# Attention's last round takes the next FFN's work one tile at a time, and attention's query weights are loaded while expert rows are scattered

**Profile.** One profiled execution on the slowest core, in us unless ns is written; L12 is line 12 of the kernel. 1 busy time (PEld: TensorE's weight loads), 2 busy tenths in 40 slices (PEclk: granted clock), 3 DMA queues, 4 the chain that ended last, 5 costly groups with the idle time before them and its releaser, 6 DMA issues. The chain is left out here.

```text
span 1042.0 us, 21990 instructions
## 1 busy us (share of the span) xinstructions
PE 977.8 (94%) x6711; PEld 895.7 (86%) x6711; DVE 686.4 (66%) x1969; ACT 602.3 (58%) x1502; POOL 389.9 (37%) x427
## 2 busy tenths in 40 slices
PE   8997999988999999999999999999989799899996
PEld 7887998887899898989899989989978788799885
DVE  7853544877776776677676766766777655545365
ACT  4234764366666657657647657666677542567531
POOL 3873653763511233211513112412132465223274
PEclk9997999999999999999999999999999799899998
DMA  9327573332011111101111110111111122365334
GB/s 321 133 102 243 162 203 100 87 98 79 25 38 42 42 42 41 61 1 41 47 35 61 40 42 0 61 41 41 39 59 31 24 76 72 90 208 164 115 106 137
DMA packets 81566, 87.30 MB, mean 84 GB/s; under 512 B 15008, under 2 KB 66896, under 8 KB 81488
## 3 DMA queue, kind: packets, MB, share of 16 engines
q1 hardware_dynamic: 64848, 59.17, 18.3%
q0 software_dynamic: 6144, 16.79, 5.1%
q10 hardware_dynamic: 10496, 10.49, 2.9%
HBM read 43.43 MB, written 26.21 MB: 67 GB/s over the span
## 5 line engine op out<-in xcount | busy, mean ns | idle before, releaser
L1514 POOL TENSOR_SCALAR at_weights<-at_weights,at_rsum 128x128 f32<-128x128 f32 (+1 forms) x128 | 96.3, 764 | 414.3 <-DVE at_rsum L1776 414.3
L1647 ACT ACTIVATE at_weights<-at_weights,at_neg_max 128x128 f32<-128x128 f32 (+1 forms) x256 | 113.9, 450 | 10.7 <-DVE at_neg_max L1769 9.7
L1780 DVE SCALAR_TENSOR_TENSOR at_headT_lo<-ps,at_bias,at_headT_hi 128x512 fp32r<-128x512 f32 x64 | 48.1, 751 | 86.2 <-ACT at_headT_hi L1685 86.2
L483 ACT ACTIVATE f_silu<-ps 128x512 f32<-128x512 f32 (+1 forms) x48 | 28.6, 596 | 115.4 <-PE ps L127 115.2
L681 POOL DMA_INDIRECT f_gathered<-expert_out,f_gather_ix_all x64 | 69.2, 1081 | 36.8 <-issue 19.1
L125 PE MATMUL ps<-at_weightsT_hi,at_v_hi 128*128 128x256 f32 (+1 forms) x256 | 70.9, 277 | 9.3 <-DVE at_weightsT_lo L143 8.4
L125 PE MATMUL ps<-xT_hi,at_wq_hi 128*128 (+1 forms) x256 | 73.1, 285 | 6.5 <-DVE at_k L1780 3.8
L1642 ACT ACTIVATE at_weightsT_hi<-ps 128x384 fp32r<-128x384 f32 x128 | 55.8, 489 | 38.9 <-PE ps L2046 36.5
L635 POOL DMA_INDIRECT expert_in<-f_xn,f_scatter_ix x64 | 65.5, 1023 | 27.1 <-issue 18.9
L981 DVE TENSOR_TENSOR f_prod<-f_silu,ps 128x320 f32<-128x320 f32 x64 | 31.3, 489 | 66.5 <-PE ps L127 40.5
L498 DVE TENSOR_TENSOR f_prod<-f_silu,ps 128x512 f32<-128x512 f32 (+1 forms) x48 | 33.0, 687 | 61.8 <-PE ps L127 42.0
(11 more groups left out here) (206 smaller groups left out, 3532.2 us busy)
## 6 DMA issues: line engine op xcount, KB each, us to landing
f_ex_rows<-expert_in SPq DMA_DIRECT2D x16, 640.0 KB, 4.4
expert_out<-f_ex_out ACTq DMA_DIRECT2D x16, 640.0 KB, 4.6
at_xT_pair_hi<-xT_hi SPq DMA_DIRECT2D x16, 512.0 KB, 3.1
at_xT_pair_lo<-xT_lo SPq DMA_DIRECT2D x16, 512.0 KB, 3.8
expert_in<-zeros SPq DMA_DIRECT2D x2, 2560.0 KB, 21.5
f_raw_wu<-in_L_ffn_w_up_gate SPq DMA_DIRECT2D x32, 128.0 KB, 3.0
x<-in_L_attn_x SPq DMA_DIRECT2D x4, 512.0 KB, 8.4
f_raw_wd<-in_L_ffn_w_down SPq DMA_DIRECT2D x16, 128.0 KB, 2.1
```

Of the source, the lines that this page charges most:

```text
L483: nc.scalar.activation(SG[0:m, q % 2, :], bank(2 * (q % 2), p=m), ACT.Silu).then_inc(s_sg, 1)
L1514: nc.gpsimd.tensor_scalar(PR[:, u, 0, cols], PR[:, u, 0, cols], RS[:, u, 0, t:t + 1], None, ALU.mult).then_inc(s_norm[0], 1)
L1647: nc.scalar.activation(PR[:, u, b, cols], PR[:, u, b, cols], ACT.Exp, bias=NM[:, u, b, t:t + 1], scale=-1.0, accum_out=SUM[:, b, t:t + 1]) ...
L1780: nc.vector.scalar_tensor_tensor(out=lo, in0=bank(b), scalar=bias, in1=hi.bitcast(F32), op0=ALU.add, op1=ALU.subtract).then_inc(s_pr_lo, 1)
```

**Timings so far.**

- median of 3: 1043.2 us (1042.7 to 1044.42)
- profiled execution: 1043.77 us, span 1042.0 us
- mean granted TensorE clock: 0.978

**Reference program.**

```python
x = x + 0.5 * ffn(layernorm(x))
x = x + attention(layernorm(x))      # 8 sequences of 256 rows, 16 heads of 128, causal
x = x + 0.5 * ffn(layernorm(x))

def ffn(x):                          # E = 8 experts, K = 2 per row, I = 176, J = 704
    logits = x @ router
    topk_logits, sel = top_k(logits, 2);  cw = softmax(topk_logits)
    pos_all = cumsum(one_hot(sel)) - one_hot(sel)     # a row's place within its expert
    C = ceil(T * K / E * 1.25)                        # 640 places in each expert
    buf[e, place] = x[row]                            # scatter; beyond C a row is dropped
    gate, up = split(buf @ w_up_gate);  out = (silu(gate) * up) @ w_down
    y = cw * gather(out)
    return y + (silu(x @ Wg) * (x @ Wu)) @ shared_w_down
```

**Modification.** Attention's last round gets one extra projection tile in each of six steps instead of one or two in five. The work of chunk 1's router (logits, choice, places) leaves the round and stands after it, with PSUM places of its own. On VectorE the pieces are smaller and are called ahead of the keys, ahead of the head or at the end of a step, and layer norm's statistics of chunk 1 are split over two steps. ScalarE and GpSimd take the splitting of shared weights in single pieces. On SyncE the query weights of attention are loaded ahead of the wait for the scatters, and its key, bias and output-bias loads come after the loads of the second expert. The computed values are the same.

```diff
@@ -550,10 +557,11 @@
         for z in range(2):
             sp.dma_start(raw_dn[z * LO:z * LO + JR, JF, :], w["shared_w_down"][JF * P:J, :]).then_inc(s_wd_raw, 16)
 
-    def sync_first_expert(sp):
+    def sync_first_expert(sp, while_scattered):
         sp.wait_ge(s_ex_pad, 2)
         load_up(sp, 0)
         load_down(sp, 0)
+        while_scattered(sp)
         for c in range(NCH):
             sp.wait_ge(s_scat[c], 16 * TOP_K * CT)
         load_rows(sp, 0)
...
@@ -576,7 +584,6 @@
             sp.dma_start(xbuf[z * half * P:(z + 1) * half * P, :].rearrange("(p r) d -> p r d", p=P),
                          C.zeros[:, None, :].broadcast_to([P, half, D])).then_inc(s_fill, 16)
         load_x(3)
-        sync_first_expert(sp)
 
     def load_up(sp, e):
...
@@ -592,8 +599,8 @@
     def load_rows(sp, e):
         sp.dma_start(XE[:], xbuf[bass.ds(e * CAP, CAP), :].rearrange("(s p) d -> p s d", p=P)).then_inc(s_xe, 16)
 
...
@@ -602,6 +609,11 @@
             sp.wait_ge(s_ewd_hi, e + 1)
             sp.wait_ge(s_ewd_lo, e + 1)
             load_down(sp, e + 1)
+
+        next_expert(0)
+        after_second(sp)
+        with sp.Fori(1, E - 1) as e:
+            next_expert(e)
 
     def sync_out(sp):
...
@@ -1328,7 +1346,7 @@
     QR = HD // CHUNK
     assert NPR % 2 == 0 and NW == 2 and NQ == 2 * QR
 
-    EXTRA = {2: 2, 3: 1, 4: 2, 5: 2, 7: 1}
+    EXTRA = {1: 1, 2: 1, 3: 1, 5: 1, 6: 1, 7: 1}
 
     def extras(d, u):
         return sum(n for s, n in EXTRA.items() if s < u) if isinstance(d, int) and d == NR - 1 else 0
...
@@ -1362,8 +1380,8 @@
     def last_head():
         return extra_tile(SL - 1) + EXTRA[SL - 1]
 
-    TURNED, LOGITS, POSITIONS = {0: (2, 0), 1: (4, 0)}, {0: (3, 0), 1: (5, 0)}, {0: (5, 1), 1: (7, 0)}
-    LGAT, POAT = 7 * CHUNK, 7 * CHUNK + P
+    TURNED, LOGITS, POSITIONS = {0: (1, 2), 1: (5, 7)}, {0: 3}, {0: 6}
+    LGAT, POAT = (PB * CHUNK, (PB + 1) * CHUNK, (PB + 1) * CHUNK), (PB + 1) * CHUNK + P
     at_of = lambda m: bank_of(m) * CHUNK
...
@@ -1397,10 +1415,12 @@
         for to, at in ((XV.hi, XT.hi), (XV.lo, XT.lo)):
             sp.dma_start(to[:].bitcast(F32), at[:, :, cols].bitcast(F32)).then_inc(s_xv, 16)
 
-    def sync_early(sp):
+    def sync_queries(sp):
         for r in range(QR):
             sp.dma_start(RQ[:, r, :, :], io["L0_attn_Wq"][:, q_quarter(r)]
                          .rearrange("(k p) n -> p k n", p=P)).then_inc(s_wq_in, 16)
+
+    def sync_early(sp):
         for j in range(HG):
             load_k(sp, 0, j)
...
@@ -1479,19 +1499,21 @@
             then.pool_up_lo(pool, KD * g + k, g, k)
 
     def pool_then_6(pool):
+        pool.wait_ge(then.s_carry, 1)
+        then.pool_up_lo(pool, 5, 2, 1)
+        pool.wait_ge(s_pr, value_tile(NR - 1, 1, CT - 1) + 1)
+        then.pool_pads(pool)
+
+    def pool_then_7(pool):
+        then.pool_scatter(pool, 0, range(2))
+        then.ln.root_and_shift(nc.gpsimd, C, 2)
         for j in range(3):
             then.pool_down_lo(pool, j, slice(2 * j, 2 * j + 2))
-        pool.wait_ge(s_pr, value_tile(NR - 1, 1, CT - 1) + 1)
-        then.pool_pads(pool)
-
-    def pool_then_7(pool):
-        then.ln.root_and_shift(nc.gpsimd, C, 2)
-        then.pool_scatter(pool, 0, range(3))
-
-    pool_then = {0: lambda pool: then.ln.root_and_shift(nc.gpsimd, C, 0),
-                 1: lambda pool: then.ln.root_and_shift(nc.gpsimd, C, 1),
-                 2: lambda pool: pool_then_up(pool, 0), 3: lambda pool: pool_then_up(pool, 1),
-                 5: lambda pool: pool_then_up(pool, 2), 6: pool_then_6, 7: pool_then_7}
+
+    pool_then = {0: lambda pool: then.ln.root_and_shift(nc.gpsimd, C, 0), 2: lambda pool: pool_then_up(pool, 0),
+                 3: lambda pool: (then.pool_up_lo(pool, 2, 1, 0), then.ln.root_and_shift(nc.gpsimd, C, 1)),
+                 4: lambda pool: then.pool_up_lo(pool, 3, 1, 1), 5: lambda pool: then.pool_up_lo(pool, 4, 2, 0),
+                 6: pool_then_6, 7: pool_then_7}
 
     def pool_main(pool):
         def split_k(g, j):
...
@@ -1567,7 +1589,7 @@
         group(NG - 1, False, True)
 
     def pool_rest_of_then(pool):
-        then.pool_scatter(pool, 0, range(3, TOP_K * CT))
+        then.pool_scatter(pool, 0, range(2, TOP_K * CT))
         then.pool_scatter(pool, 1, range(CT))
         then.ln.root_and_shift(nc.gpsimd, C, 3)
...
         act.nop(nofuse=True).then_inc(s_pr_hi, 1)
 
-    def act_then_up(act, g):
-        for k in range(KD):
-            then.act_up_hi(act, g, k)
+    def act_then_up(act, pieces):
+        for i in pieces:
+            then.act_up_hi(act, i // KD, i % KD)
 
     def act_then_1(act):
+        act_turned(act, 0, 0)
+        act_then_up(act, (0,))
+
+    def act_then_2(act):
+        act_turned(act, 0, 1)
+        act_then_up(act, (1,))
+
+    def act_then_3(act):
+        act_pass(act, LOGITS[0])
+        act_then_up(act, (2,))
+
+    def act_then_5(act):
+        act_turned(act, 1, 0)
+        act_then_up(act, (4,))
+
+    def act_then_6(act):
+        act_pass(act, POSITIONS[0])
+        act_then_up(act, (5,))
+
+    def act_then_7(act):
+        act_turned(act, 1, 1)
+        for j in range(3):
+            then.act_down_hi(act, slice(2 * j, 2 * j + 2))
+
+    def act_open_and_rows(act):
         act.wait_ge(s_cleared, 1)
         then.act_open(act)
         then.ln.normalise_act(nc, act, X, 0)
-        act_then_up(act, 0)
-
-    def act_then_2(act):
-        act_turned(act, 0)
-        act_then_up(act, 1)
-
-    def act_then_3(act):
-        act_pass(act, LOGITS[0])
-        then.ln.normalise_act(nc, act, X, 1)
-
-    def act_then_4(act):
-        act_turned(act, 1)
-        act_then_up(act, 2)
-
-    def act_then_5(act):
-        act_pass(act, LOGITS[1])
-        act_pass(act, POSITIONS[0])
-        for j in range(3):
-            then.act_down_hi(act, slice(2 * j, 2 * j + 2))
-
-    def act_then_7(act):
-        act_pass(act, POSITIONS[1])
-        then.ln.normalise_act(nc, act, X, 2)
-
-    act_then = {1: act_then_1, 2: act_then_2, 3: act_then_3, 4: act_then_4, 5: act_then_5, 7: act_then_7}
+
+    act_then_head = {1: act_open_and_rows, 4: lambda act: then.ln.normalise_act(nc, act, X, 1)}
+    act_then = {1: act_then_1, 2: act_then_2, 3: act_then_3, 4: lambda act: act_then_up(act, (3,)), 5: act_then_5,
+                6: act_then_6, 7: act_then_7}
 
     act_between = {6: act_rows, 8: act_rows_and_split, 10: lambda act: ln.split_hi(nc, act, XT, ps, 1, LNB[1])}
 
...
@@ -1706,6 +1731,8 @@
                     norms(n, s % 2)
                 if s == SL - 1 and not last:
                     queries(d + 1)
+                if last and s in act_then_head:
+                    act_then_head[s](act)
                 if not (first and s == 0):
...
@@ -1729,6 +1756,7 @@
         m = last_head()
         head(m, bank_of(m), NH - 1, (HG - 1) % 2)
         then.act_slot(act, 1)
+        then.ln.normalise_act(nc, act, X, 2)
         act_turned_later(act, 2, 0)
...
@@ -1836,6 +1864,8 @@
                 sums(n, s % 2, 0)
                 if s % HG == 1:
                     values(d, s // HG, (3,))
+                if last and s in dve_then_keys:
+                    dve_then_keys[s](dve)
                 if not (last and s == SL - 1):
                     keys(key_tile(d, s, first), tile_bank(d, lambda d: key_tile(d, s, first)), head_of(d, s + 1))
                 sums(n, s % 2, 1)
@@ -1843,6 +1873,8 @@
                     queries(d + 1)
                 if s % HG == 1 and not (first and s == 1):
                     add_y(NW * d + s // HG - 1)
+                if last and s in dve_then_head:
+                    dve_then_head[s](dve)
                 if not (first and s == 0):
...
@@ -1864,76 +1896,77 @@
             round(d, False, False)
         round(NR - 1, False, True)
         weightsT(SL * NR - 1)
+        dve_turned(dve, 1, 1)
         then.dve_slot(dve, 0)
+        dve_later_rank(dve, 1)
         m = last_head()
         head(m, bank_of(m), NH - 1, (HG - 1) % 2)
         then.dve_slot(dve, 1)
         add_y(NW * NR - 1)
+        dve_later_slots(dve, 1)
         dve_turned_later(dve, 2, 0)
 
-    def dve_turned(dve, c):
-        for k in range(KD):
...
@@ -2118,27 +2151,28 @@
         pe.wait_ge(then.s_su_late, 3 * KD)
         then.pe_slot(pe, 0)
         m = last_head()
-        pe.wait_ge(s_pr_lo, extra_tile(SL - 1))
+        pe.wait_ge(s_pr_lo, extra_tile(SL - 1) + 1)
+        pe_later_logits(pe, 1)
         outputs(HG - 2, range(CT))
         head(n, HG - 1, m, bank_of(m))
         then.pe_slot(pe, 1)
         pe.wait_ge(s_pr_lo, m + 1)
+        then.pe_positions(pe, 1, POAT, then.s_pos)
         outputs(HG - 1, range(CT))
+        pe.wait_ge(then.s_rank, 7 + 2)
         pe_turned_later(pe, 2, 0)
 
-    def pe_extra(pe, tile):
-        m = extra_tile(*tile)
+    def pe_extra(pe, s):
+        m = extra_tile(s)
         pe.wait_ge(s_pr_lo, m - 1)
         return at_of(m)
 
-    def pe_turned(pe, c):
...
```

(175 more changed lines are left out.)

5 lines of the change are left out of this document (2 added, 3 removed).

**After the run.** Change in run time: -0.54%.

The changed kernel takes 1037.56 us in the median (1036.46 to 1038.44) against 1043.66 us for the kernel before, timed beside it: a ratio of 0.9946 with a 95% interval of 0.9933 to 0.9959. By the ratio it is faster by 5.6 us (4.3 to 7.0 us). The time lies within the range that was stated, 1026 to 1039 us, but the gain is less than half of the 11.5 us forecast. The profiled execution took 1038.44 us, with a span of 1036.5 us.

What follows compares the result with a forecast made beforehand. TensorE was taken to bound the kernel, so its idle time and the low clock behind it count. The terms 9.8 - 2.5 + 2.2 + 2 gave a gain of 11.5 us: 1031.7 us, range 1026 to 1039 us.

Steps and rivals of the forecast that it cites:

- The 2.5 us given back at the last head: Last round: chunk 1's choice and count, with a cast like that of 2.37 us, delay the last head; about 2.5 us lost.
- 6.5 less 2.5, 4.0 us: Last round's idle time: step 6's stop of 6.54 us taken out, about 2.5 us given back at the last head.
- The clock term: Last round, behind step 6's stop: granted clock 0.67 over ten microseconds would return to 1.00, gaining 3.3 us.
- the one on the first expert's rows in the first FFN: First FFN: rows loaded without query loads beside them land 2.2 us sooner, and 2 us of clock are kept.
- The rival of the prediction: Last round: VectorE work ahead of keys or head costs 1 us a step; about 1044 us, chance within 0.2% 0.06.

**Why the gain came, and why it was half of what was predicted.**

The forecast was a gain of 11.5 us; measured were 5.6 us.

**The main cause.** Before the change, VectorE counted chunk 1's choices and took chunk 2's moments at the end of step 6 of attention's last round, and TensorE stood still for 6.54 us until VectorE had the next weights ready. The change takes both pieces out of that place, and TensorE waits 0.63 us there. When VectorE was kept busy for 5.5 us at that point of the changed kernel, a stop of 5.78 us came back and the time went from 1037.56 to 1044.45 us, 0.17% above the kernel before. So by the medians the stop and the low clock behind it account for the whole gain of 5.6 us. In the trace of that run the round is 4.9 us longer, of the 6.2 us that the change took from it; another 0.76 us is that the stop was 6.54 us before. No run here shows a gain from the rest of the spreading.

**Of the 6.54 us, 2.7 us were not VectorE's own work.** This part was missed in the prediction, which counted the cast of 2.37 us as the cast's price and expected to pay one like it at the new place. The cast works on 8 numbers in each partition and takes 0.18 us at its new place; for chunk 0 it took 0.17 us in the kernel before too. In the kernel before chunk 1's cast ran into GpSimd, as the timeline of GpSimd and of VectorE shows:

```profile
819.38 3.79 POOL L143 TENSOR_TENSOR f_sh_down_lo<-f_raw_down,f_sh_down_hi 128x512 fp32r<-128x512 f32 x3
...
823.57 0.64 POOL L618 MEMSET f_ex_tail<- 128x640 f32 x1
```

```profile
820.65 0.75 DVE L1780 SCALAR_TENSOR_TENSOR at_headT_lo<-ps,at_bias,at_headT_hi 128x512 fp32r<-128x512 f32 x1 [1.71 <-ACT at_headT_hi L1685]
821.32 0.61 DVE L839 TENSOR_TENSOR f_gap<-f_top 128x4 f32<-128x4 f32 x1
...
824.26 0.17 DVE L844 TENSOR_SCALAR f_slot_base<-f_expert_of 128x8 f32<-128x8 f32 x1
```

GpSimd worked without a break from 819.38 to 824.21 us. The difference of the top values, on 4 numbers, took 0.61 us instead of 0.14, and the cast behind it ended only with GpSimd's last memset; the next instruction of VectorE starts at 824.26. With GpSimd's three subtractions moved to the next step and nothing else changed, its memsets ended at 818.37 us, ahead of the cast at 819.31 us; the cast took 0.16 us, the stop 3.88 us, and the kernel 1039.35 us against 1042.5 us. The change does not cut these three subtractions into single pieces, as it does for the other shared weights: it moves them together to the next step. The Trainium skill, page "SBUF — State Buffer", section "SBUF: two separate sides", calls the port pair that VectorE and GpSimd share "an **exclusive lock**, not a bandwidth split", which whichever starts first holds for its whole instruction; of VectorE's instructions it names those with two inputs in SBUF and those in a two-port mode. This trace agrees in that the two small VectorE instructions took 0.47 and 2.2 us longer beside GpSimd's. It also shows the cast held past the end of one GpSimd instruction, through the three memsets behind it. Not every VectorE instruction is held: the one that starts at 820.65 us, on 512 numbers in each partition and with one of its two tensors read from PSUM, took 0.75 us beside GpSimd, and 0.75 us as well with GpSimd idle.

**The 2.5 us given back at the last head were too large.** The prediction counted them because chunk 1's choice and count now stand ahead of that head on VectorE. The timeline of the changed kernel has no stop of TensorE over 0.5 us ahead of the last head's products; the next stop, 0.70 us for the residual stream x, was 0.88 us before. What the round paid instead are two new waits, 2.03 us for normalised rows from ScalarE and 1.33 us ahead of chunk 1's logits, while three older ones are gone:

```profile
778.00 0.38 PE L125 MATMUL ps<-at_weightsT_hi,at_v_hi 128*128 128x256 f32 x1 [1.40 <-DVE at_weightsT_lo L143]
...
781.28 0.66 PE L2140 MATMUL ps<-ident,f_xn 128*128 128x128 f32 x4 [1.23 <-DVE at_headT_lo L1780]
...
800.41 0.66 PE L2140 MATMUL ps<-ident,f_xn 128*128 128x128 f32 x4 [0.79 <-DVE at_v_lo L143]
```

All idle time of the round fell from 12.0 to 6.7 us, by 5.3 us, where 6.5 less 2.5, 4.0 us, had been forecast.

**The clock term was too large: 3.3 us forecast, 0.9 to 1.7 us found.** The prediction expected full clock behind the old stop. That stretch did run at 0.50 for nearly 7 us, which is a loss of about 3.3 us (window: length, TensorE busy, granted clock, DMA share, GB/s):

```profile
829.70:836.40 6.70, 6.64 (x38) 0.50 0.07 26
```

But the low clock comes in other places of this round too, also with TensorE never idle. In the kernel before it stands in 814 to 816 us, right behind chunk 1's router matmuls; in the changed kernel in 792 to 794 us and in 832 to 834 us, right behind the router matmuls of chunk 0 and of chunk 1. First the kernel before, then the changed one:

```profile
814.00:816.00 2.00, 2.00 (x9) 0.50 0.00 0
```

```profile
792.00:794.00 2.00, 2.00 (x8) 0.50 0.00 0
```

Where such a stretch falls differs between executions: with the stop put back, and with the load order put back, it came behind the wait of 2.04 us for normalised rows, in 774 to 776 us, and not behind chunk 0's router matmuls. Summed over windows of 2 us (busy time by the missing share of the clock, an estimate), the low clock cost about 5.2 us in the old round and 3.4 us in the new one, 1.7 us less; the busy time of the same 665 matmuls went from 94.89 to 94.00 us, 0.9 us less. Why the two differ is open. The prediction took the clock of one stretch as lost by the stop and set nothing against it.

**The step that failed outright is the one on the first expert's rows in the first FFN, 4.2 us.** The prediction said that the query loads beside them made the first rows land in 6.7 us instead of 4.5 us, and that ahead of them they would save 2.2 us of waiting and 2 us of clock. The landing time of 6.7 us was the largest of three loads in the window, and it belongs to the second expert's rows, issued at 87.47 us, which TensorE does not wait for. Each load by itself in the kernel before, the first rows and then the second:

```profile
DMA to landing us min/median/max: 4.5/4.5/4.5
```

```profile
DMA to landing us min/median/max: 6.7/6.7/6.7
```

TensorE waited 6.55 us before the change and 6.42 us after it. The wait is the time from TensorE's last shared matmul until the last scatters have landed, and then the load itself. From the issue of that load to TensorE's first matmul on the rows it took 4.76 us with the query loads right behind it and 4.63 us without them, so they cost 0.1 us and not 2.2 us. The new order has a cost of its own: the key and bias loads stand ahead of the third expert's rows, which are issued 3.7 us later, and TensorE waits 2.15 us for them. With only the key and bias loads put back, this stop was gone. The load order alone, on the kernel before, took 1044.06 us against 1042.85 us. So a term of 4.2 us gained was a loss of about 1.2 us, a miss of 5.4 us in the 5.9 us between the forecast gain and the measured one. The other terms nearly cancel: 1.3 us more of idle time was gained in the round than forecast, and 1.6 to 2.4 us less of the clock. That is luck, as the 2.5 us for the last head and the 3.3 us for the clock were both too large. How the query loads and the key loads share that loss stays open: with only the key and bias loads put back the kernel took 1037.08 us, and with all of them put back 1035.66 us, whose intervals overlap. The time fell within the range of 1026 to 1039 us although this term had the wrong sign.

**The rival of the prediction did not happen.** It held that work ahead of keys and head in every step would cost 1 us a step. The round's idle time apart from the big stop went from 5.5 us (12.0 less 6.54) to 6.1 us (6.7 less 0.63): 0.6 us for all eight steps.

**What to carry to other kernels.**

Before a wait is put down to the load or the instruction beside it, ask for that one instance: a largest value over a window may belong to an instance that nobody waits for. Where a small VectorE instruction is ten times slower in one place than in all others, look at what GpSimd does in the same microseconds; here it was enough to move three GpSimd instructions to the next step. A low clock behind a stop may be counted as gained only after looking whether the new order has stretches of low clock of its own.

**What the runs showed of the hardware.**

A stop of TensorE of 3.88 us still had the granted clock at 0.50 behind it, until about 831 us; one of 6.54 us had it until about 836.5 us. Behind a stop of 2.03 to 2.04 us it stayed at 1.00 in the trace of the changed kernel, and fell to 0.50 in the traces with the load order and with the stop put back. The clock also fell to 0.50 with TensorE busy throughout, behind a run of matmuls of 8 and 16 columns. VectorE's cast of 8 numbers in each partition took 0.16 us with GpSimd at rest and 2.37 us with GpSimd busy, and it waited through one subtraction and three memsets of GpSimd that came back to back, not only through the one that was running.
